# Graph attention with a mixture of experts: the first chunk's mask conversion moves from VectorE to ScalarE

### What does this kernel compute?

```python
def _L0_gnn_ref(node_matrix, adjacency_matrix, Wks, Wqs, Wvs, Wo):
    n = adjacency_matrix.shape[0]
    adj = jnp.maximum(adjacency_matrix, jnp.eye(n, dtype=adjacency_matrix.dtype))
    keys = jnp.einsum('nj,hjk->hnk', node_matrix, Wks)
    queries = jnp.einsum('nj,hjk->hnk', node_matrix, Wqs)
    values = jnp.einsum('nj,hjk->hnk', node_matrix, Wvs)
    key_dim = Wks.shape[-1]
    atts = jnp.einsum('hqk,hmk->hqm', queries, keys) / key_dim ** 0.5
    atts = atts - 1e+16 * (1.0 - adj)[None, :, :]
    atts = jax.nn.softmax(atts, axis=-1)
    return jnp.einsum('hqm,hmk,hko->qo', atts, values, Wo)
...
x = x + _L0_gnn_ref(_layernorm(x, axis=-1), adj, L0_gnn_Wks, L0_gnn_Wqs, L0_gnn_Wvs, L0_gnn_Wo)
x = x + _L0_ffn_ref(_layernorm(x, axis=-1)[None], ...)[0]
```

### What was edited?

The conversion of the 16 mask tiles leaves VectorE. ScalarE does it by a copy with a bias of -1: tiles 0 and 1 ahead of step 0, tiles 2 to 10 between the value copies of step 0, tile 11 at its end, tiles 12 to 15 each ahead of one of the first four pairs of copies of step 1. VectorE's masked maxima wait for the tile that they read.

```diff
@@ scalar_plan(n)
+            if n == 0:
+                at = [out_.index(("V", t)) for t in (1, 3, 5, 7, 9, 11, 12, 13, 14)]
+                for t, i in reversed(list(zip((2, 3, 4, 5, 6, 7, 8, 9, 10), at))):
+                    out_.insert(i + 1, ("M", t))
+                scored += [("M", 11)]
+            if n == 1:
+                at = [out_.index(("P", k)) for k in range(4)]
+                for k, i in reversed(list(enumerate(at))):
+                    out_.insert(i, ("M", 12 + k))
             out_ += scored + ([("X", TC - 1, 0), ("X", TC - 1, 1)] if is_late(n) else [])
@@ ScalarE
+            def clear(t):
+                act.wait_ge(s_diag, t + 1)
+                act.activation(mask[:, t, :], mask[:, t, :], ACT.Copy, bias=-1.0).then_inc(s_mask, 1)
+
+            for t in range(2):
+                clear(t)
+
             def step(n, off):
                 for it in scalar_plan(n):
                     kind = it[0]
+                    if kind == "M":
+                        clear(it[1])
@@ VectorE
-            unmasked = list(range(NT))
-
-            def masks(count):
-
-                for t in unmasked[:count]:
-                    dve.wait_ge(s_diag, t + 1)
-                    dve.tensor_scalar(mask[:, t, :], mask[:, t, :], -1.0, None, ALU.add).then_inc(s_mask, 1)
-                del unmasked[:count]
-
-            masks(1)
-
             def step(n, off):
                 for it in plan(n):
                     kind = it[0]
-                    if n == 0 and kind in ("K", "S"):
-                        masks(2 if kind == "S" and it[1] > 0 else 1)
...
-                        if n == 0:
-                            dve.wait_ge(s_mask, t + 1)
+                        if n < FIRST:
+                            dve.wait_ge(s_mask, NT if n == 1 and t == TC - 1 else n * TC + t + 1)
                         if n == 1 and t == 0 and half == 0:
-                            dve.wait_ge(s_mask, NT)
                             dve.wait_ge(s_vstored, 16 * (NT // TC))
```

### What did one profiled run look like?

The page is one execution under the profiler, slowest core; times in us unless marked ns, Lnnn a source line. Parts: engine busy times, 40 slices in busy tenths (PEclk is TensorE's granted clock), DMA queues, the critical chain, the costliest instruction groups (busy, mean ns, idle before and its releaser), DMA issues. The chain is left out here.

```text
span 1156.2 us, 19619 instructions
## 1 busy us (share of the span) xinstructions
PE 1036.3 (90%) x5700; PEld 845.5 (73%) x5700; DVE 948.1 (82%) x1929; ACT 770.5 (67%) x1449; POOL 259.6 (22%) x279
## 2 busy tenths in 40 slices
PE   3779999999999999999999999999999668999990
PEld 2668877787787878777877877787788546777760
DVE  7589978888898889788888878888897569888885
ACT  1358878787887878787878878887887332444440
POOL 3130112001200211120021102101101313177760
PEclk9899999999999999999999999999999767999996
DMA  9940011001001000100100010001000397033327
GB/s 155 146 146 1 1 38 28 1 18 32 14 0 37 23 5 0 37 28 1 29 21 15 0 37 23 5 0 46 0 1 1 103 262 266 28 97 101 102 82 236
DMA packets 43335, 62.56 MB, mean 54 GB/s; under 512 B 10816, under 2 KB 34048, under 8 KB 43008
## 3 DMA queue, kind: packets, MB, share of 16 engines
q1 hardware_dynamic: 36544, 45.04, 13.8%
q0 software_dynamic: 6720, 16.78, 7.3%
HBM read 51.32 MB, written 14.68 MB: 57 GB/s over the span
## 5 line engine op out<-in xcount | busy, mean ns | idle before, releaser
L627 DVE TENSOR_TENSOR pl<-pt,ph 128x512 fp32r<-128x512 f32 x512 | 333.3, 684 | 60.9 <-ACT ph L530 59.4
L616 DVE CUSTOM_DVE_ANT_0 pr<-slot,mask 128x1024 f32<-128x1024 f32 x256 | 309.3, 1217 | 39.4 <-issue 25.6
L530 ACT ACTIVATE ph<-pt 128x512 fp32r<-128x512 f32 x512 | 292.8, 598 | 71.8 <-PE pt L475 56.5
L475 PE MATMUL pt<-ident,pr 128*128 128x128 f32 x2048 | 300.4, 274 | 27.3 <-DVE pl L627 19.6
L525 ACT ACTIVATE pr<-pr,nbias 128x1024 f32<-128x1024 f32 x256 | 294.2, 1149 | 33.9 <-DVE nbias L621 33.6
L475 PEld LDWEIGHTS pt<-ident,pr 128*128 128x128 f32 x2048 | 249.4, 141 | 89.4 <-DVE pl L627 23.4
L409 PE MATMUL po<-ph,v 128*128 128x512 f32 x512 | 236.9, 463 | 2.3 <-DVE pl L627 2.3
L362 POOL TENSOR_TENSOR xacc<-xacc,y 128x512 f32<-128x512 f32 x64 | 82.8, 1294 | 624.8 <-ACT y L541 624.8
L459 PE MATMUL slot<-kh,q 128*128 128x512 f32 x512 | 205.0, 400 | 17.3 <-DVE mx L616 11.2
L460 PE MATMUL slot<-kl,q 128*128 128x512 f32 x512 | 202.0, 394 | 0.0
L410 PE MATMUL po<-pl,v 128*128 128x512 f32 x512 | 201.4, 393 | 0.0
(11 more groups left out here) (165 smaller groups left out, 1200.7 us busy)
## 6 DMA issues: line engine op xcount, KB each, us to landing
w<-in_L_ffn_expert_w_dram SPq DMA_DIRECT2D x16, 384.0 KB, 9.1
mask<-in_adj_dram POOLq DMA_DIRECT2D x4, 1024.0 KB, 28.1
kh<-kh SPq DMA_DIRECT2D x16, 256.0 KB, 2.8
kl<-kl SPq DMA_DIRECT2D x16, 256.0 KB, 3.1
v_all<-pr SPq DMA_DIRECT2D x4, 1024.0 KB, 4.8
raw_v<-v_all SPq DMA_DIRECT2D x14, 256.0 KB, 2.6
w<-in_L_ffn_expert_w_dram SPq DMA_DIRECT2D x16, 192.0 KB, 9.6
b<-in_L_ffn_expert_b_dram SPq DMA_DIRECT2D x1, 3072.0 KB, 17.5
```

What stands on the lines that cost most here:

```text
L475: last = pe.transpose(pts[kt % WAYS][:, t * P:(t + 1) * P], pr[:, m % 2 * TC + t, kt * P:(kt + 1) * P], ident[:, :])
L530: act.activation(ph[:, kt % RING, :], pts[kt % WAYS][:, :], ACT.Copy).then_inc(s_ph, 1)
L616: dve.tensor_tensor_reduce(pr[:, i, cols], slots[k % 2][:, :], mask[:, qt, cols], 1.0, -3.0e38, ALU.add, ALU.max, mx[:, i, half:half + 1]) ...
L627: dve.tensor_tensor(pl[:, kt % RING, :], pts[kt % WAYS][:, :], f32(ph[:, kt % RING, :]), ALU.subtract).then_inc(s_pl, 1)
```

### How fast was the old version?

| what | measured |
|---|---|
| time, median of 3 (lowest to highest) | 1158.6 us (1158.31 to 1159.15) |
| the profiled execution: its time, its span | 1158.24 us, 1156.2 us |
| TensorE, share of the span | 90% |
| VectorE, share of the span | 82% |
| ScalarE, share of the span | 67% |
| mean granted TensorE clock | 0.964 of full speed |
| last exponential of step 0 | starts at 77.65 us, its accumulator is read by 78.88 us |
| table load before the first exponential | 1.28 us, at 55.48 us |
| ScalarE busy from 80 to 90 us, from 90 to 100 us | 6.44 us, 8.40 us |

### What happened to the run time?

The edit hardly moved the run time (+0.46%).

The changed kernel takes 1163.93 us (median of 5 runs, 1163.52 to 1164.26), against 1158.6 us before: a ratio of 1.0046, with a 95% interval of 1.0031 to 1.006, so it is 3.6 to 7.0 us slower. The profiled execution has a span of 1161.9 us instead of 1156.2 us, with a mean granted TensorE clock of 0.958 instead of 0.964.

The account below looks back on a forecast made before the run. VectorE was to bound the first chunk, then wait for ScalarE; TensorE was full from 90 us. Adding 4.8 us and some 1.5 us, less up to 1 us, gave about 5.5 us later: 1164.0 us, range 1160.0 to 1168.0 us.

Parts of the forecast that it names:

- ScalarE's full queue: From 50.87 us to the first probability copy ScalarE must do 34.5 us of work, including conversions 4 to 12 (16.9 us).
- the first term: Step 0: the first copy of transposed probabilities comes at 84.9 us instead of 80.14, 4.8 us late.
- the second: Step 1: conversions 13 to 15 (5.6 us) before three pairs, with ScalarE waits of about 4 us, add some 1.5 us.
- the gain that was taken off: Low keys' second half no longer waits behind a 1.2 us conversion; its copy may land up to 1 us earlier.
- VectorE sets the pace in the first chunk, ScalarE has waits: From 60 to 70 us VectorE is busy for 9.87 of 10 us, ScalarE for 5.15.
- A conversion costs 1.88 us on ScalarE and there is no discount for bytes: Each 2048-wide conversion on ScalarE takes 1.88 us, estimated from its copies of 512 (0.593 us) and 1024 (1.023 us).
- The first probability copy comes at 84.9 us, 4.8 us late: Step 0: 34.5 us of ScalarE work from 50.87 us gives 85.4 us, taken as 84.9 for overlap, instead of 80.14.
- Tiles 13 to 15 add some 1.5 us in step 1: Before the next three pairs these conversions take 5.6 us against ScalarE waits of about 4 us: some 1.5 us more.
- From 90 us on TensorE is full, so a delay that reaches the second chunk's transposes stays to the end: From 90 us TensorE is busy for 10.00 of 10 us, so a delay reaching those transposes is never recovered.
- The second half of the low keys need not wait behind a conversion, and its copy may land up to 1 us earlier: Before the scores, this key copy no longer waits behind a 1.2 us conversion, gaining up to 1 us.
- The strongest way to the other side, 1.2 us for a conversion on ScalarE: Nine conversions cost 10.8 us, first probability copy near 79 us, kernel near 1156.5 us; chance of faster 0.09.

### Why was the prediction right?

The kernel became 5.3 us slower in its median because ScalarE was given the conversions in the one stretch in which it had too little room for them. The main cause: in step 0, from the second masked maximum to the first copy of transposed probabilities (the first stretch), the time grew from 26.49 to 30.90 us, by 4.41 us, and ScalarE, which had waits there before, shows none in the changed kernel; the 30.90 to 30.92 us were the same in every kernel with tiles 0 to 12 on ScalarE, whatever else was changed. With tiles 11 to 15 put back on VectorE behind its last maximum the stretch was 28.70 us and the kernel took 1161.03 us; with only tiles 0 to 3 on ScalarE it was 26.49 us and the kernel took 1158.25 us, beside 1158.37 for the one before.

The prediction added 4.8 us in step 0 and 1.5 us in step 1, took off some 0.8 us for an earlier copy of the keys, and came to 5.5 us. The main mechanism, ScalarE's full queue, was right. That the sum came so near is in part luck: the first term was 0.4 us too large for the same start of the scores, the second had the right size with one of its two causes missing, and the gain that was taken off did not show.

- "VectorE sets the pace in the first chunk, ScalarE has waits": right, and it is why moving 16 conversions costs only 5 us and not 30. Four of them fell into early waits and were free, as said. In the stretch from the value copy at 50.87 us to the last exponential ScalarE's waits before the change added up to 10.7 us in the timeline (1.11, 1.69, 1.51, 0.29, 1.67, 1.88, 1.06 and 1.50). Seven conversions of 1.80 us from start to start, 12.6 us, went there; one wait of 0.96 us was left at its start, the rest was filled, and the last exponential came 2.2 us late, measured from the second maximum. The next two conversions stood between that exponential and the first probability copy and cost another 2.2 us, less than their 3.6 us, since ScalarE had waited 1.27 us there for TensorE's transposes.
- "A conversion costs 1.88 us on ScalarE and there is no discount for bytes": right. The 16 took 1894 to 1966 ns, 1920 ns in the mean, against some 1.22 us on VectorE. The Trainium skill, "ScalarE: Activation LUTs", section "What ACT_TABLE_LOAD costs", gives 186 ns and 0.833 ns per element for an activation whose scale and bias are immediates, by which an estimate for 2048 elements is 1.89 us, and says that consecutive ones overlap by about 93 ns. The page names fp32 and bf16 there; for these bytes the trace agrees: the shortest took 1894 ns, and the next instruction began 1.80 us after a conversion's start (52.34 to 54.14 us).
- "The first probability copy comes at 84.9 us, 4.8 us late": the term was a little large. It came at 83.81 us, 3.67 us late, or 4.41 us from the same start of the scores. Of the 1.1 us between 84.9 and 83.81, 0.58 us are an earlier begin: the value copy from which the sum was counted came at 50.29 us instead of 50.87. The other 0.5 us are the length of the work, 33.52 us instead of 34.0, and there two errors offset each other. The overlap of consecutive instructions was taken at 0.5 us in all, while the nine conversions alone have nine times some 0.1 us; and a wait of 0.96 us, which the sum put at nothing, was left.
- "Tiles 13 to 15 add some 1.5 us in step 1": the size was right (1.41 us from the first probability copy to the fourth masked maximum of step 2, the second stretch), the cause only in part. With these three put back on VectorE 1.15 us of it stayed. What the prediction put at nothing is TensorE's clock. In the changed kernel TensorE waited 8.49 us for the late exponentials (4.90 us before) and, after three blocks, 1.92 us more for VectorE's first difference, and ran at a granted clock of 0.50 from 80 to 85 us and 0.69 from 85 to 90, where it had 0.79 and 1.00 before. When products whose results are not used were put into both of these waits, and tiles 13 to 15 stayed on VectorE, the clock stayed at 1.00 and the second stretch took 29.94 us, 1.42 us less than without these products and 0.27 us less than before, where the clock was not full either. Against these 29.94 us, by one trace each, the lower clock alone costs 1.42 us (31.36), the three conversions alone 1.20 us (31.14), and both together 1.68 us (31.62). Since either cause alone costs about 1 us against the kernel before (1.15 and 0.93 us), the right size says little about the cause.
- "From 90 us on TensorE is full, so a delay that reaches the second chunk's transposes stays to the end": right. The shift was 5.08 us at the fourth masked maximum of step 2 and 5.31 us at the last one of the attention part.
- "The second half of the low keys need not wait behind a conversion, and its copy may land up to 1 us earlier": not borne out. The copy (the last of four that bring the keys' high and low parts into place) was issued earlier, 4.02 us after the first of the four copies instead of 5.08 us, but TensorE's scores began 13.82 us after that first issue instead of 13.65 us. So the release did not move against the first issue. The DMA engines were full there before and after the change (a DMA share of 1.06 from 40 to 50 us), with the adjacency matrix still on its way; that this is the reason was not tested. The trace that shows this, SyncE's issues and then TensorE's first score product after the change:

```profile
31.82 0.49 SPq L277 DMA_DIRECT2D kh<-kh  x1
33.09 0.48 SPq L277 DMA_DIRECT2D kl<-kl  x1
34.58 0.46 SPq L277 DMA_DIRECT2D kh<-kh  x1
35.84 0.46 SPq L277 DMA_DIRECT2D kl<-kl  x1
```

```profile
45.64 0.77 PE L468 MATMUL slot<-kh,q 128*128 128x512 f32 x1 [6.30 <-DMA kl<-kl]
```

  The start of the scores itself differs between executions: with the same early conversions on ScalarE it lay between 44.54 and 46.92 us, and it was 46.23 us in the kernel before.
- "The strongest way to the other side, 1.2 us for a conversion on ScalarE": it did not happen; ScalarE needed 1.92 us.

The relief of VectorE was real and bought nothing: its last maximum began 5.2 us earlier (69.71 instead of 74.92 us; 4.5 us from the same start of the scores), and it then waited 13.20 us for ScalarE.

### What carries over to other kernels?

Before work is moved from a full engine to one with waits, add up the waits of the receiving engine in that very stretch, up to the instruction that others wait for, and price the work on the receiving engine: here 10.7 us of waits were to take seven conversions of 1.80 us each (12.6 us), and the two that stood behind the last exponential had 1.3 us. The share of busy time over the whole kernel (82% against 67%) pointed the wrong way. Only the conversions for which the receiving engine has room are free, as the four in early waits were; a split with only some of tiles 4 to 10 on ScalarE was not tried. A delay that makes TensorE wait can also cost it its clock, so the loss may be larger than the delay itself: here, with tiles 13 to 15 back on VectorE, TensorE waited 8.5 us and soon after 1.9 us, its mean granted clock was 0.57 from 80 to 90 us, and 1.15 us were lost in a stretch in which no conversion stood.

### What did the runs show of the hardware that was not expected?

- VectorE's conversions and GpSimd's work slowed each other. Before the change, GpSimd's subtraction of 128x1024 took 3.23 us beside VectorE's first two conversions, which took 4.89 us together (2.35 us for two at 55.12 us, where GpSimd idled); with VectorE idle there it took 2.37 us. The records fit two engines that take turns: the subtraction ended at 30.07 us, and the second conversion, which began at 27.76 us, at 31.15 us. After the change ScalarE's first two conversions ran beside the subtraction and took 3.71 us together, as good as the 3.73 us of two at 80.22 us, where GpSimd idled. GpSimd's diagonal operations went from a mean of 413 ns to 292 ns. GpSimd's groups in the first 80 and 90 us, of the kernel before (with VectorE's two conversions from its timeline) and of the changed kernel:

```profile
26.26 4.89 DVE L585 TENSOR_SCALAR mask<-mask 128x2048 int8<-128x2048 int8 x2
...
L321 POOL TENSOR_TENSOR ph<-pr,ph 128x1024 fp32r<-128x1024 f32 x1 | 3.2, 3229 | 0.1
```

```profile
L330 POOL TENSOR_TENSOR ph<-pr,ph 128x1024 fp32r<-128x1024 f32 x1 | 2.4, 2367 | 0.1
```

  The Trainium skill, "SBUF — State Buffer", section "Who interferes with whom", says that a VectorE tensor_scalar in a two-port mode and a GpSimd instruction exclude each other at a shared port pair, while ScalarE waits for no one. The trace agrees in direction, with these numbers; which mode VectorE ran in no run here shows.
- While ScalarE was full, its instructions were recorded some 3% longer, but they did not follow each other any slower: the exponential took 1.14 to 1.15 us before the change and 1.17 to 1.18 us from 67 to 80 us after it, the conversion 1.90 us at 52 us and 1.97 us at 87.5 us. At 91.6 us the exponential was back at 1.15 us. From its start to the next instruction a conversion took 1.80 us early and late (52.34 to 54.14 us and, recorded at 1.95 us, 84.77 to 86.57 us), and an exponential 1.04 us to the reading of its accumulator (89.37 to 90.41 us before, 79.08 to 80.12 us after). So the longer records cost nothing here. What causes them is open; they were the same with TensorE kept at full clock (1.18 us).
